# A graph network with experts: weight pieces inside the routing pass, radial layers six steps later, two reorderings within a step

## The diff under test

In the edges ScalarE's high part of a piece moves from the end of a step to the place behind the sums. In the routing stage the 12 left pieces are loaded, split and stored within the pass, one in two groups from group 16 on, in 6 buffers instead of 4; the radial layers begin at group 8 instead of 2, their loads and stores move with them. In the messages TensorE's lengths go ahead of the next rows' w_up, and ScalarE's w0 and w1 ahead of the evictions of up.

```diff
--- before.py
+++ after.py
@@ -612,6 +612,10 @@
                         copy_rows(n)
                     if 0 <= n - 2 < EG:
                         sums(n - 2)
+                    if 0 <= n - 3 < GE_PIECES:
+                        c = n - 3
+                        act.wait_ge(whole_in[c % 2], 16 * (c // 2 + 1))
+                        act.activation(high[c % 2][:, :], whole[c % 2][:, :], ACT.Copy).then_inc(high_ready, 1)
                     if n < EG:
                         hidden(n, 0)
                         hidden(n, 1)
@@ -623,10 +627,6 @@
                     if n < EG:
                         hidden(n, 2)
                         hidden(n, 3)
-                    if 0 <= n - 3 < GE_PIECES:
-                        c = n - 3
-                        act.wait_ge(whole_in[c % 2], 16 * (c // 2 + 1))
-                        act.activation(high[c % 2][:, :], whole[c % 2][:, :], ACT.Copy).then_inc(high_ready, 1)
                 act.wait_ge(weighed, 1)
                 act.activation(weigh[:, :, :], weigh[:, :, :], ACT.Exp)
                 act.activation(wf[:, :], wf[:, :], ACT.Exp).then_inc(weighed, 1)
@@ -713,6 +713,7 @@
 
     NB = 6
     R_IN = 16
+    START = 8
     NS = 4
     SG = len(SUPERS)
     TOP = max(SUPERS) * G
@@ -733,7 +734,9 @@
         return d["X"][t.start * P:t.stop * P, :].rearrange("(p t) c -> p t c", p=P)[:, i * G:(i + 1) * G, :]
 
     FR = mybir.dt.float32r
-    W = 4
+
+    LATE = 4
+    LEFT, FIRST, W = 4 * EXPERTS - GE_PIECES, 16, 6
     with Stage(nc, "rt") as m:
         whole, high = [m.sb(f"whole{b}", [P, PIECE]) for b in range(W)], [m.sb(f"high{b}", [P, PIECE], FR) for b in range(W)]
         whole_in, high_ready, low_ready, parts_out = m.sems("whole_in", W), m.sem("high_ready"), m.sem("low_ready"), m.sems("parts_out", W)
@@ -780,7 +783,7 @@
 
         def radial_at(n):
 
-            return divmod(n - 2, 4) if 0 <= n - 2 < 2 * EG else None
+            return divmod(n - START, 4) if 0 <= n - START < 2 * EG else None
 
         with nc.Block() as block:
             @block.sync
@@ -809,6 +812,17 @@
                     sp.wait_ge(scaled_ready, u + 1)
                     sp.dma_start(d["H"].rearrange("n c -> (n c)")[u * P * 2 * GR:(u + 1) * P * 2 * GR].rearrange("(p x) -> p x", p=P),
                                  scaled[u % NS][:, :, :].rearrange("p k e -> p (k e)")).then_inc(r_out[u % NS], 16)
+
+
+                def whole_piece(i):
+                    if i >= W:
+                        sp.wait_ge(parts_out[i % W], 32 * (i // W))
+                    sp.dma_start(whole[i % W][:, :], piece(d, GE_PIECES + i)[0]).then_inc(whole_in[i % W], 16)
+
+                def parts_of(i):
+                    sp.wait_ge(low_ready, i + 1)
+                    sp.dma_start(piece(d, GE_PIECES + i)[1], high[i % W][:, :].bitcast(F32)).then_inc(parts_out[i % W], 16)
+                    sp.dma_start(piece(d, GE_PIECES + i)[2], whole[i % W][:, :]).then_inc(parts_out[i % W], 16)
 
                 rows_in_of(0)
                 for t, name in ((gate[:, :, :], "gate_w"), (rank[:, :], "expert_rank"), (gate_b[:, :], "gate_b"),
@@ -823,33 +837,24 @@
                 for u in range(2):
                     radial_in(u)
                 for g in range(4, NG):
-                    if g >= 8 and g % 2 == 0:
-                        radial_in(g // 2 - 2)
-                    if g >= 12 and g % 2 == 0:
-                        radial_out(g // 2 - 6)
+                    if g >= 14 and g % 2 == 0:
+                        radial_in(g // 2 - 5)
+                    if g >= 18 and g % 2 == 0:
+                        radial_out(g // 2 - 9)
+                    i, odd = divmod(g - FIRST, 2)
+                    if not odd and i >= LATE:
+                        parts_of(i - LATE)
+                    if not odd and 0 <= i < LEFT:
+                        whole_piece(i)
                     rows_in_of(g)
-
-                left = 4 * EXPERTS - GE_PIECES
-
-                def whole_piece(i):
-                    if i >= W:
-                        sp.wait_ge(parts_out[i % W], 32 * (i // W))
-                    sp.dma_start(whole[i % W][:, :], piece(d, GE_PIECES + i)[0]).then_inc(whole_in[i % W], 16)
-
-                for u in range(EG - 6, EG):
+                for u in range(EG - 9, EG):
                     if u + 4 < EG:
                         radial_in(u + 4)
                     radial_out(u)
-                    if u >= EG - W:
-                        whole_piece(u - EG + W)
-                for i in range(left):
-                    sp.wait_ge(low_ready, i + 1)
-                    sp.dma_start(piece(d, GE_PIECES + i)[1], high[i % W][:, :].bitcast(F32)).then_inc(parts_out[i % W], 16)
-                    sp.dma_start(piece(d, GE_PIECES + i)[2], whole[i % W][:, :]).then_inc(parts_out[i % W], 16)
-                    if 1 <= i and i - 1 + W < left:
-                        whole_piece(i - 1 + W)
+                for i in range((NG - 1 - FIRST) // 2 - LATE + 1, LEFT):
+                    parts_of(i)
                 for b in range(W):
-                    sp.wait_ge(parts_out[b], 32 * len(range(b, left, W)))
+                    sp.wait_ge(parts_out[b], 32 * len(range(b, LEFT, W)))
                 for b in range(NS):
                     sp.wait_ge(r_out[b], 16 * EG // NS)
 
@@ -953,14 +958,18 @@
                         dve.wait_ge(r_out[u % NS], 16 * (u // NS))
                     dve.tensor_tensor(scaled[u % NS][:, :, :], comp[u % NS][:, :, :], over(r3[u % 2][:, :], 2), ALU.mult).then_inc(scaled_ready, 1)
 
-                for n in range(NG + 9):
+                for n in range(NG + START + 4):
                     if n < NG:
                         stats(n)
-                    v, at = divmod(n - 5, 4)
+                    v, at = divmod(n - START - 3, 4)
                     if at < 2 and 0 <= v < EG // 2:
                         scale_radial(2 * v + at)
                     if 1 <= n <= NG:
                         aggregate(n - 1)
+                    i, even = divmod(n - FIRST - 1, 2)
+                    if not even and 0 <= i < LEFT:
+                        dve.wait_ge(high_ready, i + 1)
+                        dve.tensor_tensor(whole[i % W][:, :].bitcast(FR), whole[i % W][:, :], high[i % W][:, :].bitcast(F32), ALU.subtract).then_inc(low_ready, 1)
                     for part, late in ((logits, 3), (choose, 4), (place, 5)):
                         if n + 1 - late in ends:
                             part(ends.index(n + 1 - late))
@@ -989,9 +998,6 @@
                 then(dve.tensor_scalar(spot[:, :], expert[:, :], float(P), lane[:, 0:1], ALU.mult, ALU.add))
                 dve.tensor_copy(s.whose[:, :], spot[:, :])
                 dve.scalar_tensor_tensor(s.weights[:, :], again[:, :], float(SKIP), spot[:, :], ALU.mult, ALU.add)
-                for i in range(4 * EXPERTS - GE_PIECES):
-                    dve.wait_ge(high_ready, i + 1)
-                    dve.tensor_tensor(whole[i % W][:, :].bitcast(FR), whole[i % W][:, :], high[i % W][:, :].bitcast(F32), ALU.subtract).then_inc(low_ready, 1)
 
             @block.scalar
             def _(act):
@@ -1028,15 +1034,15 @@
                         radial_layer(*radial_at(n))
                     if 1 <= n <= NG:
                         logits(n - 1)
+                    i, odd = divmod(n - FIRST, 2)
+                    if not odd and 0 <= i < LEFT:
+                        act.wait_ge(whole_in[i % W], 16 * (i // W + 1))
+                        act.activation(high[i % W][:, :], whole[i % W][:, :], ACT.Copy).then_inc(high_ready, 1)
                     if n in ends:
                         q = ends.index(n)
                         t = columns(q)
                         act.wait_ge(aggr_done, ends[q])
                         act.activation(sd[:, t], mv[:, t, 1], ACT.Sqrt, bias=s.eps[:, 0:1]).then_inc(sd_ready, 1)
-                for i in range(4 * EXPERTS - GE_PIECES):
-                    act.wait_ge(whole_in[i % W], 16 * (i // W + 1))
-                    act.activation(high[i % W][:, :], whole[i % W][:, :], ACT.Copy).then_inc(high_ready, 1)
-
             @block.tensor
             def _(pe):
                 def mean_of_gate():
@@ -2019,13 +2025,12 @@
                         emptied(("tails", EG, 0), tails[:, :], bank_of("tails", EG, 0)[0:T, 0:C])
                     if 0 <= n - 1 <= EG:
                         squares(n - 1)
+                        weights(n - 1)
                     if 0 <= n + 1 < EG:
                         ups(n + 1)
                     if 0 <= n + 3 < EG:
                         act.wait_ge(stats_ready, n + 4)
                         act.activation(sd[:, (n + 3) % 4, :], mv[:, (n + 3) % 4, :, 1], ACT.Sqrt, bias=s.eps[:, 0:1]).then_inc(sd_ready, 1)
-                    if 0 <= n - 1 <= EG:
-                        weights(n - 1)
                     if n - 2 == EG:
                         results(EG)
 
@@ -2208,11 +2213,11 @@
                         linear(n - 1)
```

(4 more changed lines are left out.)

## The computation

```python
# 1 edges: attention, softmax over the edges of one destination
h = einsum('nf,hfo->nho', ln(x), W); scores = leaky_relu(e_s[src] + e_d[dst], 0.2)
x += relu(segment_sum(softmax_by_dst(scores) * h[src], dst))
# 2 routing and experts: one of 8 experts for each row, w1 (256x1024) and w2 (1024x256) each
idx = argmax(softmax(ln(x) @ gate_w + gate_b)); pos = rank_within_expert(idx); kept = pos < C
x += (relu(ln(x) @ w1[idx] + b1) @ w2[idx] + b2) * prob * kept
# 3 messages: a radial network of the edges, products, sums by destination
r = silu(silu(silu(edge_rbf @ M1) @ M2) @ M3); tpw = r @ M4
msg0, msg1 = segment_sum(products(tpw, (ln(x) @ W_up)[src], edge_sh), dst)
A0, A1 = msg0 @ W_lin0, msg1 @ W_lin1; vv = sum(A1 * A1, -1)
B0 = Wc0[:,0]*A0 + Wc0[:,1]*A0*A0 + Wc0[:,2]*vv + Wc0[:,3]*A0**3 + Wc0[:,4]*A0*vv
B1 = (Wc1[:,0] + Wc1[:,1]*A0 + Wc1[:,2]*A0*A0 + Wc1[:,3]*vv) * A1
x += norm(B0 @ WB0 + skip0, B1 @ WB1 + skip1)
# 4 a feed-forward net on the 9,999 rows that a router ranks highest
```

## Where the time went without the edit

| | |
|---|---|
| time, median of 3 runs | 3119.75 us (3116.93 to 3120.78) |
| the profiled execution's own time | 3124.07 us |
| its span | 3122.3 us |
| granted TensorE clock, mean | 0.922 of full speed |
| TensorE, VectorE, ScalarE, GpSimd busy, share of the span | 85%, 69%, 60%, 53% |
| routing pass, 400 to 500 us: DMA engines' mean busy share, traffic | 0.83, 225 GB/s |
| behind the pass, 570 to 640 us: DMA busy share, traffic | 0.69, 240 GB/s |
| 570 to 640 us: TensorE, ScalarE, VectorE, GpSimd busy | 0.00, 8.80, 22.68, 54.16 us |

### Profiler output for the unedited kernel

The page is one execution under the profiler, slowest core; times in us unless marked ns, Lnnn a source line. Parts: engine busy times, 40 slices in busy tenths (PEclk is TensorE's granted clock), DMA queues, the critical chain, the costliest instruction groups (busy, mean ns, idle before and its releaser), DMA issues. The chain is left out here.

```text
span 3122.3 us, 54788 instructions
## 1 busy us (share of the span) xinstructions
PE 2652.1 (85%) x18588; PEld 2377.4 (76%) x18588; DVE 2156.2 (69%) x6209; ACT 1881.2 (60%) x4198; POOL 1647.1 (53%) x1578
## 2 busy tenths in 40 slices
PE   6688499149999999999997788859989746999997
PEld 5566244049999999999997566637779636999997
DVE  5588478447777777777775677738967675555564
ACT  4566378336666667676764677739968634444443
POOL 7577457767777777777773555321101104456552
PEclk9878599679999999999998899979999868999999
DMA  8876687642322332432331333216746501111110
GB/s 264 294 233 218 202 224 227 234 167 59 97 66 70 122 127 76 137 124 75 128 129 40 121 102 108 83 64 218 242 164 243 187 23 31 34 45 47 47 39 31
DMA packets 160039, 401.34 MB, mean 129 GB/s; under 512 B 65286, under 2 KB 69526, under 8 KB 156880
## 3 DMA queue, kind: packets, MB, share of 16 engines
q0 software_dynamic: 94240, 193.73, 19.3%
q1 hardware_dynamic: 64896, 182.92, 18.1%
q10 hardware_dynamic: 624, 21.19, 1.8%
HBM read 596.38 MB, written 161.70 MB: 243 GB/s over the span
## 5 line engine op out<-in xcount | busy, mean ns | idle before, releaser
L1381 PE MATMUL bank<-moe_x_high,moe_w 128*128 128x256 f32 x2752 | 501.9, 284 | 4.5 <-issue 2.6
L1381 PEld LDWEIGHTS bank<-moe_x_high,moe_w 128*128 128x128 f32 x2752 | 431.6, 193 | 5.1 <-issue 2.8
L1393 PE MATMUL bank<-moe_w,moe_h_high 128*128 128x256 f32 x1376 | 396.3, 288 | 0.0
L1381 PE MATMUL bank<-moe_x_low,moe_w 128*128 128x256 f32 x1376 | 390.6, 284 | 0.0
L1395 PE MATMUL bank<-moe_w,moe_h_low 128*128 128x256 f32 x1376 | 389.4, 283 | 0.0
L1394 PE MATMUL bank<-moe_w,moe_h_high 128*128 128x256 f32 x1376 | 389.2, 283 | 0.0
L1267 ACT ACTIVATE moe_h_raw<-bank,moe_biases 128x256 f32<-128x256 f32 x688 | 358.6, 521 | 29.8 <-PE bank L1381 29.8
L1268 ACT ACTIVATE moe_h_high<-bank,moe_biases 128x256 fp32r<-128x256 f32 x688 | 362.4, 527 | 0.0
L1353 DVE TENSOR_TENSOR moe_h_low<-moe_h_raw,moe_h_high 128x256 fp32r<-128x256 f32 x688 | 278.6, 425 | 17.7 <-ACT moe_h_high L1268 6.1
L1381 PEld LDWEIGHTS bank<-moe_x_low,moe_w 128*128 128x128 f32 x1376 | 265.6, 193 | 0.0
L1394 PEld LDWEIGHTS bank<-moe_w,moe_h_high 128*128 128x128 f32 x1376 | 264.2, 192 | 0.0
(11 more groups left out here) (413 smaller groups left out, 8011.2 us busy)
## 6 DMA issues: line engine op xcount, KB each, us to landing
rt_rows<-scratch_X SPq DMA_DIRECT2D x40, 512.0 KB, 6.4
scratch_D<-moe_zeros SPq DMA_DIRECT2D x40, 512.0 KB
ns_rows<-scratch_X SPq DMA_DIRECT2D x40, 512.0 KB, 3.4
ns_dd<-scratch_D POOLq DMA_DIRECT2D x40, 512.0 KB, 4.9
nu_rows<-scratch_X SPq DMA_DIRECT2D x40, 512.0 KB, 3.5
out<-nu_base POOLq DMA_DIRECT2D x40, 512.0 KB
ge_whole<-in_moe_w SPq DMA_DIRECT2D x20, 512.0 KB, 4.2
rt_comp<-in_sh_row SPq DMA_DIRECT2D x80, 128.0 KB
```

The lines of the kernel that those rows point to most:

```text
L1381: last = pe.matmul(bank, w1_of(k, which, c, f), xs[:, c, :], start=(c == 0 and xs is x[0] and which == 0), stop=(c == 1 and xs is x[1]))
L1393: pe.matmul(out, h[0][:, f, rows_j], w2_of(k, 0, f), start=(f == 0), stop=False)
```

## On the chip

Run time went down by 0.8%.

The changed kernel takes 3093.69 us (median of 4 runs, 3087.8 to 3097.47) against 3120.27 us before: 26.6 us less, ratio 0.992 with a 95% interval of 0.9903 to 0.9937. Its profiled execution took 3091.79 us with a span of 3089.9 us; the granted clock is 0.923 of full speed, against 0.922.

A forecast was written before the change was run, and what follows sets the result against it. Three stages were each given their own limit: TensorE's wait for bb in the messages, GpSimd in routing and in the edges. 16 + 3 + 3 = 22 us off gave 3098 us, between 3082 and 3113.

The forecast's parts named there:

- 16 us in the messages: Messages, 20 steps: with lengths first, TensorE's 1.44 us wait for bb should go; net 0.8 us a step, 16 us in all.
- 3 us in routing: Routing: radial layers six steps later shorten the first steps and let GpSimd begin earlier, 3 us; moving pieces adds nothing.
- 3 us in the edges: Edges: GpSimd is full, busy 46.52 of 60 us plus 0.30 us before each instruction, so earlier high parts give 3 us.
- 0.65 us would be given back at the up banks: Messages: ScalarE empties the up banks behind the two w, so segment sums find banks late, about 0.65 us behind w_up.
- the pieces are not what ends the stage, so moving them takes nothing off: Routing: last parts are sent at 626.40 us, GpSimd still issues at 638.65 us, so moving pieces forward takes nothing off.
- The danger named: Routing pass: piece transfers meet busy DMA engines, last 24 steps grow 3 us each, kernel about 3130 us; slower: chance 0.06.
- GpSimd's lag of some 45 us: Routing: how far GpSimd runs behind the choice; the 72 us of longer steps would have to outlast it.
- the forecast's window: Edges: the 60 us in which GpSimd is busy 46.52 us in 45 instructions, taken to show it full.

## Review

### Why the forecast total came out right, with two of its three terms off

The forecast was 3098 us, 22 us less, as 16 us in the messages, 3 us in routing and 3 us in the edges; 3093.69 us and 26.6 us were measured. The terms measured alone are 12.6, 11.2 and 1.3 us, 25.1 us together. So the change is faster for two causes of nearly equal size: the lengths and w sooner in each messages step (the reordering of the messages alone: 3107.83 us against 3120.39 us), and a routing stage whose end comes sooner (its two parts alone: 3109.32 us against 3120.52 us). The reordering in the edges is worth nothing that can be measured (0.9997 of before, 0.9987 to 1.0007). That the total was near is luck: the messages were put too high and routing too low, and the two errors cancel.

**Messages, right in the mechanism, a step of it wrong.** The forecast said that TensorE waits 1.44 us a step for bb, that bb hangs on w, and that with w 1.8 us sooner the whole wait goes; 0.65 us would be given back at the up banks, 0.8 us a step in the end. (The 0.65 us does not come out of the two terms given for it: 1.35 and 0.60 us add up to the 1.95 us of w_up and leave nothing over.) w did come 1.79 us sooner, 8.11 us behind the start of w_b instead of 9.90 us. But the wait fell only to 0.56 us, 0.5 us came back (what follows the products with w_up starts 2.28 us behind their start instead of 1.79 us, 0.33 us of it a wait for the up banks), and the step went from 16.21 to 15.85 us, 0.36 us. The step that failed is that bb hangs on w alone. In VectorE's order the next rows' factors stand ahead of bb and need ScalarE's square root of the deviations; the change left that root behind the evictions of up, where it now comes after w. In the changed kernel VectorE waits 1.48 us for it. With nothing but the root moved ahead of w the wait at w_b is gone, the step is 15.02 us and the kernel takes 3079.5 us instead of 3093.69 us.

Fifteen steady steps of 0.36 us are 5.4 us. Most of the rest came at the stage's end, where no further rows are prepared and no root stands in between: three steps there took 15.13, 14.32 and 14.42 us instead of 16.20, 16.20 and 16.06 us, 4.6 us in all. The step behind them took 12.79 us instead of 14.46 us at a granted clock of 0.85 instead of 0.78, but it took 12.8 us in two kernels with the old order as well, so these 1.7 us cannot be put down to the order.

**Routing, mis-sized: 3 us forecast, 11.2 us measured.** It was right that GpSimd's entries (the indirect transfers that scatter the experts' entries) end the stage and that the radial layers let it begin earlier. In the three kernels with the old routing stage (the kernel before, and those with only the messages or only the edges changed) GpSimd's first entry comes 48.6, 45.9 and 46.8 us behind the end of the edges. In the three with the new one (the changed kernel, the one with its root moved ahead of w, and the one with the routing stage alone changed) it comes 43.9, 42.2 and 44.1 us behind: 3.7 us less on the mean. That is the forecast's 3 us, and it is the radial layers': with them alone moved it comes 42.8 us behind, with the pieces alone moved 46.6 us. GpSimd's further waits between its entries fall by 2.1 us on the mean, and its issues by 4.3 us; the three make 10.1 us of the 10.2 us that the stage is shorter on the mean. What the forecast left out is two things.

First, the step "the pieces are not what ends the stage, so moving them takes nothing off" is true of the kernel before and no longer when GpSimd ends sooner. The pieces' last store was sent only 12.3 us ahead of GpSimd's last issue (626.40 and 638.65 us), and its transfer still had to land. With the radial layers later alone the pieces became the end, as GpSimd ended sooner and the pieces' last store went out some 5 us later: the next stage began 11.59 us behind GpSimd instead of 7.07 us, and the kernel gained 4.2 us. With the pieces alone moved it gained nothing that can be told (0.9984 to 1.0003 of before). With both it gained 11.2 us, and the next stage began 7.09 us behind GpSimd. That both together gain more than the parts added up (6.8 us) is not shown by the times, whose intervals reach up to 9.0 and 5.0 us for the parts; what shows it is the 4.5 us of that wait, there with the radial layers alone and gone with both.

Second, GpSimd's 160 issues themselves became shorter, 171.9 us before and 167.5 us after on the means of the same two times three kernels. An issue takes 0.97 us, and longer when it starts while VectorE runs an operation on two tiles of SBUF (the core's on-chip memory); it then ends about 0.84 us after that operation. Two places show it, the kernel with the radial layers alone (pieces behind the pass) and the changed kernel (pieces within it):

```profile
599.72 1.23 DVE L995 TENSOR_TENSOR rt_whole<-rt_whole,rt_high 128x1024 fp32r<-128x1024 f32 x1 [3.60 <-ACT rt_high L1039]
...
599.83 1.97 POOL L866 DMA_INDIRECT scratch_moe_table<-rt_entry,rt_slot  x1 [0.30 <-issue]
```

```profile
559.78 1.23 DVE L972 TENSOR_TENSOR rt_whole<-rt_whole,rt_high 128x1024 fp32r<-128x1024 f32 x1 [1.15 <-ACT rt_high L1040]
...
560.77 1.08 POOL L870 DMA_INDIRECT scratch_moe_table<-rt_entry,rt_slot  x1 [0.30 <-issue]
```

The first issue starts 0.11 us into the subtraction of a piece (599.72 to 600.95 us), ends 0.85 us behind it and takes 1.97 us; the second starts 0.99 us into it, ends 0.84 us behind it and takes 1.08 us. Summed over the stage, issues whose end fits a piece's subtraction lost 7.3 us in 10 places in the kernel before and 1.2 us in 9 places in the changed one; over the two times three kernels it is 5.5 us and 2.2 us on the mean. VectorE's scaling of the radial outputs cost 9.2 us and 7.7 us. With the pieces alone moved the issues took 172.3 us, no less than before: the pieces' share was 4.1 us, but that of the radial outputs 11.0 us. Why issues and operations meet as they do was not tried. The Trainium skill ("SBUF — State Buffer", section "Who interferes with whom") says that a VectorE instruction with two SBUF inputs contends with a GpSimd instruction that reads SBUF; the trace agrees for these indirect transfers, which end 0.84 us behind the operation's end.

**The danger named was real but not reached.** The forecast's way to end slower was that the pieces' transfers lengthen the pass by more than GpSimd's lag of some 45 us. The DMA engines did fill up, 0.99 busy instead of 0.83 from 400 to 500 us, and the last slots came 19 us later, counted from the end of the edges; that is less than the lag, so nothing of it reached the end: GpSimd's last entry still came 34.3 us behind the last slots (67.2 us before).

**Edges, right that they can give little.** Three us were forecast, because GpSimd is full there; with the high parts alone moved the kernel took 3119.2 us against 3120.52 us, 1.3 us less and within the noise. From 250 to 310 us GpSimd is full before and after (46.52 and 46.54 us in 45 instructions of 60 us, and 0.30 us ahead of each). It is not so in the first 175 us, where its waits of over 1 us add up to 30.4 us before and 26.9 us with the high parts moved; the forecast's window does not cover them. VectorE's 35.9 us of waits for high parts went and the time stayed. The 6.5 us between the two profiled executions are within the scatter: the end of the edges lies between 346.6 and 353.0 us in five kernels with the old order and between 346.1 and 350.4 us in three with the new one. For the same reason the routing stage's 13.9 us there is too much: 290.0 us is the mean of the three old stages and 279.8 us of the three new ones, 10.2 us.

### What to carry to other kernels

Before pricing a wait by the operation that releases it, read the waiting engine's own order: what stands ahead of the released operation, and what that needs, is the next bound; here one instruction of 0.29 us left in its old place cost 14.2 us. Where two chains end a stage close to each other, shortening one alone gives only the distance between them, so two changes that give little each can be worth more together. A stage boundary scatters by several us from one execution to the next (here 346.6 to 353.0 us for the same edges; why was not tried); split a gain by stage from several kernels that share the stage, not from one pair.

### What the runs showed of the hardware

GpSimd's indirect transfers, 0.97 us to issue, took up to 1.97 us in the kernel before when VectorE was in an elementwise operation on two SBUF tiles. Over the eight profiled kernels 210 of the routing stage's issues start in such an operation of 128x688 or 128x1024 that has more than 0.2 us left; 207 of them end 0.84 to 0.85 us behind the operation, and the other three, which start within 0.05 us of its start, are not held. An operation with one input does not do it: 245 issues that start in VectorE's row statistics or its reductions take 0.97 us. In the kernel before 39 of the 160 issues are longer by more than 0.03 us, 18.2 us in all, of which 9.2 us fall to the scaled radial outputs and 7.3 us to the pieces, more than the whole change gained in the stage.
